# A transformer decoder layer on one core: the ends of the context patches for all batches in one pass, decay matrices for four batches at a time

## The edit

The ends of all batches are placed in one pass ahead of the loop. Each end is split into a high and a low digit (its token number divided by 16, and the remainder); both become one-hot rows for all 48 columns at once, and three matmuls with 256 columns count the ends of all batches, (batch, high digit) on the partitions. VectorE masks and reduces that, clamps it to 1 and scans along the 16 low digits; one matmul adds what lies in earlier high digits. The result (112 x 16) is stored to DRAM and loaded back onto all partitions as `ends` for 16 x 112 tokens. In the loop, once in four slots, VectorE makes the plugs of four batches (448 columns), TensorE multiplies them by `depool` in one matmul and ScalarE copies four matrices out in one activation. `hits_of`, the hit sum, the sign and the scan for each batch are gone.

```diff
 CAND = 2 ** ROUND_BITS - 1
+TA = T // RD
 DV = 4
...
         "ones": np.ones((128, 128)),
-        "iota_t": np.broadcast_to(t, (PC, T)),
+        "iota_r": np.broadcast_to(np.arange(RD), (PC, RD)),
+        "own_b": p[:T, None] // TA == np.arange(B)[None, :],
+        "before_a": (p[:T, None] // TA == p[None, :T] // TA) & (p[:T, None] < p[None, :T]),
         "depool": depool,
...
         "before_e": same_e & (p[:, None] < p[None, :]),
-        "iota_r": np.broadcast_to(np.arange(RD), (T, RD)),
         "batch": np.broadcast_to(np.arange(BE) // E, (T, BE)),
...
+def group(b):
+
+    return b // STEP + 1 if isinstance(b, int) else b // STEP + 1
+
+
 def slots(eng, slot):
...
         place = sb("place", [PC, 3, PCH * B])
-        hit = sb("hit", [PC, STEP, PCH, T], BF16)
-        is_end = sb("is_end", [T, T])
-        ends = sb("ends", [T, T])
-        plug = sb("plug", [T, 2, T])
+        slot_of = sb("slot_of", [PC, PCH * B], I32)
+        high = sb("high", [PC, PCH * B], I32)
+        low = sb("low", [PC, PCH * B], I32)
+        is_high = sb("is_high", [PC, PCH, B, TA], BF16)
+        is_low = sb("is_low", [PC, PCH, B, RD], BF16)
+        own_hits = sb("own_hits", [T, B, RD])
+        hit_count = sb("hit_count", [T, RD])
+        is_end = sb("is_end", [T, RD])
+        ends_row = sb("ends_row", [T, RD], BF16)
+        ends_at = sb("ends_at", [T, RD], BF16)
+        before_ab = sb("before_ab", [T, T], BF16)
+        ends = sb("ends", [T, B, T], BF16)
+        plug = sb("plug", [T, STEP, T])
...
         hp = sb("hp", [T + 1, STEP, D])
-        dep = sb("dep", [T + 1, 2, T])
+        dep = sb("dep", [T + 1, STEP, T])
         logit = sb("logit", [T, STEP, E])
...
             sp.dma_start(b2r[:], bcast(b2.rearrange("e d -> (e d)"), T)).then_inc(ld_b2, 16)
+            sp.wait_ge(ends_ready, 1)
+            sp.dma_start(ends_d, ends_at[:]).then_inc(st_ends, 16)
+            sp.wait_ge(st_ends, 16)
+            sp.dma_start(ends[:].rearrange("p b t -> p (b t)"), bcast(ends_d.rearrange("a r -> (a r)"), T)).then_inc(ld_ends, 16)
             for s in range(EU):
...
                     act.activation(xnT[:, p].rearrange("p k t -> p (k t)"), tp[0][:, 0:KD * T], ACT.Copy).then_inc(xnT_ready, 1)
-                if has(k - 1):
-                    p = (j + 1) % 2
-                    act.wait_ge(dep_full, k)
-                    act.activation(dep[0:T, p, :], tp[1][0:T, 0:T], ACT.Copy).then_inc(dep_ready, 1)
+                if has(k - 1) and j == 1:
+
+                    act.wait_ge(dep_full, group(k - 1))
+                    need(act, xa_full, k - 1)
+                    act.activation(dep[0:T].rearrange("t j n -> t (j n)"), tp[1][0:T, 0:STEP * T], ACT.Copy).then_inc(dep_ready, 1)
                 if has(k):
...
                     act.activation(kT[:, p].rearrange("p c t -> p (c t)"), tp[1][:, 2 * T:4 * T], ACT.Copy).then_inc(kT_ready, 1)
-                if has(k):
-
-                    act.wait_ge(ends_full, k + 1)
-                    act.activation(is_end[:], tp[0][0:T, 0:T], ACT.Sign).then_inc(ends_read, 1)
                 if has(k + 1):
...
+            def count_ends():
+
+                pe.wait_ge(hit_ready, 1)
+                for c in range(PCH):
+                    last = pe.matmul(sc[2][0:T, 0:B * RD], is_high[:, c].rearrange("p b a -> p (b a)"),
+                                     is_low[:, c].rearrange("p b r -> p (b r)"), start=(c == 0), stop=(c == PCH - 1))
+                last.then_inc(ends_full, 1)
+                pe.wait_ge(row_ready, 1)
+                pe.matmul(sc[3][0:T, 0:1], before_ab[:], ends_row[:, RD - 1:RD], start=True, stop=True).then_inc(offset_full, 1)
+
             def slot(k, j):
...
                     sum_lengths()
+                if isinstance(k, int) and k == 0:
+                    count_ends()
                 if has(k - 1):
...
                     last.then_inc(wo_full, 1)
-                if has(k - 1):
-
-                    need(pe, plug_ready, k)
-                    pe.matmul(tp[1][0:T, 0:T], const("depool"), plug[:, (j + 1) % 2, :], start=True, stop=True).then_inc(dep_full, 1)
+                if has(k - 1) and j == 1:
+
+                    need(pe, plug_ready, group(k - 1))
+                    pe.matmul(tp[1][0:T, 0:STEP * T], const("depool"), plug[:].rearrange("t j n -> t (j n)"),
+                              start=True, stop=True).then_inc(dep_full, 1)
                 if has(k + 1):
...
                     need(pe, kT_ready, k)
-                    need(pe, dep_ready, k)
+                    if j == 1:
+                        need(pe, dep_ready, group(k - 1) if has(k - 1) else 0)
                     flip(tp[1], qn[:, j % 2], KD)
                     flip(tp[1][:, KD * T:], phi[:, j % 2, D:2 * D], KD).then_inc(tqk_full, 1)
-                if has(k):
-
-                    need(pe, hit_ready, k + 1)
-                    need(pe, xnT_ready, at_most_all(k + 2))
-                    need(pe, x1nT_ready, k - 1)
-                    for c in range(PCH):
-                        last = pe.matmul(tp[0][0:T, 0:T], ones_b[0:PC, 0:T], hit[:, j, c, :], start=(c == 0), stop=(c == PCH - 1))
-                    last.then_inc(ends_full, 1)
                 if has(k + 1):
...
                     need(pe, sm_ready, k * 4)
+                    if isinstance(k, int) and k == 0:
+                        pe.wait_ge(ends_ready, 1)
                     need(pe, logit_read, k - 2 + HEAD if not isinstance(k, int) or k >= 2 else 0)
...
                             need(pe, xnT_ready, at_most_all(k + 2))
-                            need(pe, ends_read, at_most_all(k + 1))
                             flip(tp[0], xn[:, 1, (j + 3) % STEP], KD).then_inc(t2_full, 1)
...
                             need(pe, kT_ready, at_most_all(k + 1))
-                            need(pe, dep_ready, at_most_all(k))
                             flip(tp[1], xr[:, (j + 2) % STEP, 0:D], KD).then_inc(t3_full, 1)
...
                     p = (j + 1) % 2
-                    need(pe, dep_ready, k)
                     need(pe, hp_ready, k)
-                    pe.matmul(mm[1][0:T, 0:D], dep[:, p, :], hp[:, (j + 3) % STEP, :], start=False, stop=True).then_inc(xa_full, 1)
+                    pe.matmul(mm[1][0:T, 0:D], dep[:, (j + 3) % STEP, :], hp[:, (j + 3) % STEP, :], start=False, stop=True).then_inc(xa_full, 1)
...
-            def hits_of(b, j):
-
-                dve.tensor_tensor(hit[:, j], const("iota_t").rearrange("p (c t) -> p c t", c=1).to_broadcast([PC, PCH, T]),
-                                  place[:, 2].rearrange("p (b c) -> p b c", c=PCH)[:, b, :].rearrange("p (c a) -> p c a", a=1).to_broadcast([PC, PCH, T]),
-                                  ALU.is_equal).then_inc(hit_ready, 1)
+            def ends_of_patches():
+
+                wide = "p (c b) -> p c b"
+                link(dve.tensor_scalar(slot_of[:].rearrange(wide, c=PCH), place[:, 2].rearrange("p (b c) -> p c b", c=PCH), FAR, -FAR, ALU.min, ALU.max))
+                dve.tensor_scalar(high[:], slot_of[:], 4, None, ALU.arith_shift_right)
+                dve.tensor_scalar(low[:], slot_of[:], RD - 1, None, ALU.bitwise_and).then_inc(digits_ready, 1)
+                dve.wait_ge(digits_ready, 1)
+
+                def one_hot(dst, digit_of, n):
+                    return dve.tensor_tensor(dst.rearrange("p c b n -> p (c b) n"), digit_of[:].rearrange("p (m n) -> p m n", n=1).to_broadcast([PC, PCH * B, n]),
+                                             const("iota_r")[:, 0:n].rearrange("p (m n) -> p m n", m=1).to_broadcast([PC, PCH * B, n]), ALU.is_equal)
+
+                one_hot(is_high[:], high, TA)
+                one_hot(is_low[:], low, RD).then_inc(hit_ready, 1)
+
+            def ends_before_tokens():
+
+                dve.tensor_copy(before_ab[:], const("before_a"))
+                dve.wait_ge(ends_full, 1)
+                dve.tensor_tensor(own_hits[:], sc[2][0:T, 0:B * RD].rearrange("p (b r) -> p b r", b=B),
+                                  const("own_b").rearrange("p (b r) -> p b r", r=1).to_broadcast([T, B, RD]), ALU.mult).then_inc(own_ready_b, 1)
+                dve.wait_ge(own_ready_b, 1)
+                dve.tensor_reduce(hit_count[:], own_hits[:].rearrange("p b r -> p r b"), AX.X, ALU.add).then_inc(count_ready_b, 1)
+                dve.wait_ge(count_ready_b, 1)
+                dve.tensor_scalar(is_end[:], hit_count[:], 1.0, None, ALU.min).then_inc(end_ready, 1)
+                dve.wait_ge(end_ready, 1)
+                dve.tensor_tensor_scan(ends_row[:], const("ones")[0:T, 0:RD], is_end[:], 0.0, ALU.mult, ALU.add).then_inc(row_ready, 1)
+                dve.wait_ge(row_ready, 1)
+                dve.wait_ge(offset_full, 1)
+                dve.tensor_tensor(ends_at[:], ends_row[:], sc[3][0:T, 0:1].to_broadcast([T, RD]), ALU.add).then_inc(ends_ready, 1)
+
+            def plugs_of(b):
+
+                if isinstance(b, int) and b == 0:
+                    dve.wait_ge(ld_ends, 16)
```

(34 more changed lines are left out.)

## The computation

```python
bidx = jnp.cumsum(patch_lens, axis=1) - 1
boundary_mask = jnp.zeros((bsz, seqlen), dtype=jnp.int32)
boundary_mask = boundary_mask.at[jnp.arange(bsz)[:, None], bidx].set(1)
# s: scan of the patches along the rows with a constant decay
depool = s.reshape(bsz, plen, D_MODEL)
plug = jnp.clip(jnp.cumsum(boundary_mask, axis=1) - 1, 0, plen - 1)
depool_out = depool[jnp.arange(bsz)[:, None], plug]
return depool_out + h
```

## Where the time went without the edit

| | before |
|---|---|
| time, median of 3 runs (lowest, highest) | 372.07 us (371.88, 376.24) |
| profiled execution: its own time, its span | 372.88 us, 370.4 us |
| TensorE matmuls busy | 293.3 us, 79% |
| VectorE busy | 279.5 us, 75% |
| ScalarE busy | 183.1 us, 49% |
| GpSimd busy | 161.0 us, 43% |
| chain that ended last | PE 51%, DVE 23%, POOL 8%, issue 7%, ACT 6% |

### Its profile

How to read it: one execution, slowest core, us unless ns; L and a number is a source line. 1 busy time by engine, 2 the same in 40 slices (tenths; PEclk the granted TensorE clock), 3 DMA queues, 4 the chain that set the end, 5 groups by cost and what they waited for, 6 DMA issues and landing times.

```text
span 370.4 us, 7172 instructions
## 1 busy us (share of the span) xinstructions
PE 293.3 (79%) x2253; PEld 221.3 (60%) x2253; DVE 279.5 (75%) x772; ACT 183.1 (49%) x495; POOL 161.0 (43%) x214
## 2 busy tenths in 40 slices
PE   2497999999999999999998541113189999999993
PEld 1144556566566665666665420102189999999992
DVE  2758899899998999989988527775528777887761
ACT  2124355355444554444554224570057887778960
POOL 2214575456644566545655200000522576554443
PEclk9859999999999999999999855555569999999998
DMA  7998001110111101110000000000114887777522
GB/s 231 275 325 281 0 14 52 53 40 12 51 50 50 29 21 50 50 50 19 31 27 26 25 27 14 0 1 0 29 50 143 249 222 205 254 216 217 135 27 25
DMA packets 23441, 33.09 MB, mean 89 GB/s; under 512 B 2441, under 2 KB 18573, under 8 KB 23309
## 3 DMA queue, kind: packets, MB, share of 16 engines
q1 hardware_dynamic: 20572, 29.08, 25.7%
q0 software_dynamic: 2848, 3.75, 5.7%
HBM read 27.26 MB, written 5.56 MB: 89 GB/s over the span
## 4 chain that ended last, share of the span: by engine, by line
PE 51%; DVE 23%; POOL 8%; issue 7%; ACT 6%; DMA 2%; POOLq 1%; DVEq 0%; ACTq 0%
POOL rot L435 5%; PE sc L799 4%; PE sc L801 4%; PE sc L800 4%; PE mm L726 4%; PE mm L813 4%; PE mm L815 4%; PE mm L814 4%; DVE phi L1010 3%; PE sc L734 3%; DVE hits L1053 3%; PE mm L654 3%; PE mm L739 3%; PE mm L674 3%; ACT neg L530 3%
## 5 line engine op out<-in xcount | busy, mean ns | idle before, releaser
L475 POOL DMA_INDIRECT out<-yo,idx x16 | 33.2, 2077 | 45.3 <-DVE yo L1141 43.1
L419 POOL TENSOR_SCALAR spread<-mv 112x1 f32<-112x1 f32 x48 | 13.8, 287 | 86.1 <-DVE mv L905 85.0
L461 POOL DMA_INDIRECT xg<-rows,idx x16 | 19.7, 1234 | 50.4 <-DVE idx L1106 44.3
L799 PE MATMUL sc<-x_hi,w_hi 128*128 128x224 f32 x128 | 36.2, 283 | 1.3 <-DVE x_lo L1114 1.3
L1133 DVE TENSOR_TENSOR h_lo<-h_raw,h_hi 128x448 fp32r<-128x448 f32 x32 | 20.0, 625 | 22.1 <-ACT h_hi L584 22.0
L813 PE MATMUL mm<-w_hi,h_hi 128*112 128x256 f32 x128 | 36.5, 285 | 0.0
L800 PE MATMUL sc<-x_lo,w_hi 128*128 128x224 f32 x128 | 36.1, 282 | 0.0
L801 PE MATMUL sc<-x_hi,w_lo 128*128 128x224 f32 x128 | 36.1, 282 | 0.0
L815 PE MATMUL mm<-w_hi,h_lo 128*112 128x256 f32 x128 | 35.8, 280 | 0.0
L814 PE MATMUL mm<-w_lo,h_hi 128*112 128x256 f32 x128 | 35.8, 280 | 0.0
L1005 DVE TENSOR_TENSOR sm<-sc,tab 112x448 f32<-112x448 f32 x64 | 35.5, 613 | 0.2
(11 more groups left out here) (181 smaller groups left out, 807.5 us busy)
## 6 DMA issues: line engine op xcount, KB each, us to landing
w1s<-w SPq DMA_DIRECT2D x8, 1024.0 KB, 6.7
w2s<-w SPq DMA_DIRECT2D x8, 1024.0 KB
cx<-ctx_patches SPq DMA_DIRECT2D x16, 224.0 KB, 2.8
rows<-xr SPq DMA_DIRECT2D x16, 115.5 KB, 1.9
out<-xs SPq DMA_DIRECT2D x16, 112.0 KB, 2.5
xs<-x SPq DMA_DIRECT2D x3, 448.0 KB, 8.1
b2r<-b SPq DMA_DIRECT2D x1, 896.0 KB, 11.4
wqkv<-wqkvT SPq DMA_DIRECT2D x1, 768.0 KB, 5.5
```

The costliest lines, as they stand in the source:

```text
L475: pool.indirect_dma_start(out_rows, bass.IndirectOffsetOnAxis(ap=idx[:, h, e:e + 1], axis=0), yo[:, e % EU, h, :], None, compute_op=ALU.ad ...
L799: pe.matmul(got, w1_hi[:, s, d, f], x_hi[:, s, t], start=(d == 0), stop=False)
```

## Expected

A ring of waits through TensorE's projections and the rotation on VectorE, GpSimd and ScalarE sets the slot. Ahead of the loop +5.1 us (+1.6 and +3.5), in it -2.6: together +2.5, 374.5 us, range 370.5 to 379.

## On the chip

New time over old: 1.0099, so slower.

| | before | after |
|---|---|---|
| time, median of 18 executions (lowest, highest) | 372.80 us (371.54, 376.67) | 377.54 us (376.12, 379.08) |
| ratio to before, 95% interval | | 1.0099 [1.0068, 1.0129] |
| profiled execution: its own time, its span | 372.88, 370.4 us | 376.82, 374.4 us |
| TensorE matmuls busy | 293.3 us | 293.0 us |
| VectorE busy | 279.5 us | 265.2 us |

The kernel became slower by about 1%. Executions of one kernel lie on more than one level here (those of the kernel before at 371.1 to 373.5 and at 374.3 to 377.0 us), so medians of many executions are compared, a ratio leaves out executions more than 1.5% above the fastest of the same kernel, and a profile shows one execution.

What follows compares the result with a forecast made beforehand.

Steps and rivals of the forecast that it cites:

- the two main terms: Ahead of the loop the added pass costs +5.1 us; in the loop the lighter slots give -2.6 us.
- The loop, forecast -2.6 us: Over 16 batches, three slots in four lose 0.35 us each and every fourth is 0.4 us longer: -2.6 us.
- a ring of waits: Mid-loop, key sum to projection product on TensorE, then rotation through VectorE, GpSimd, ScalarE, VectorE and back, sets the 11.73 us slot.
- that became idle time: In the loop, the VectorE time freed by the change mostly becomes idle time; no size given.
- The one-hot comparisons, forecast +1.6 us: Before phi, three short operations and two one-hot comparisons, 336 and 768 wide, replace one comparison of 0.51 us: +1.6 us.
- TensorE's stand in the first batch's slot, forecast +3.5 us: In slot 0 TensorE waits before the first projection product for VectorE's work through the scan, 4.3 us instead of 0.8: +3.5 us.
- the rival of a slow clock for a further slot: After standing in slot 0 TensorE stays slow another slot, some 5 us more, 380 us; no separate chance given.
- The store and the reload of the ends: Ahead of the loop, the store and reload should land before the first plug; no time added.

## Looking back

### Why the prediction was right, and where it missed

The forecast was 374.5 us, a little slower, with a range up to 379; the kernel took 377.54 us (372.80 before). The direction and the two main terms held. The forecast added 5.1 us ahead of the loop and took 2.6 off in it; the profiled executions show 4.01 and 2.05, and besides 3.08 us in the last slots and -1.04 behind them, for which the sum had no term. That the time lies in the range is partly luck, as these errors have opposite signs.

**Main cause.** The change moves work out of a loop in which little of it was in the way, and puts a serial pass ahead of the loop, where every step is waited for. In the traces the pass delays the key sum of the first batch's slot by 4.01 us (31.24 to 35.25), and the loop gives back 2.05 us. With the pass added to the kernel before, and its loop left alone, it took 378.93 us, 1.0141 of the kernel before; with the new loop and no pass it took 370.13 us, against 372.96 for the kernel before beside it. On top, TensorE's clock now falls one slot earlier at the end of the loop, 3.08 us in the profiled executions.

**The loop, forecast -2.6 us: right.** The forecast took a ring of waits through TensorE's projections and the rotation on three other engines, and counted only what left TensorE's part of it: 0.35 us in three slots of four, and in the fourth a wide depool product of 0.75 us instead. Measured: 11.25 to 11.44 us in three slots (the last one 11.08) instead of about 11.7, 12.03 in the fourth, the wide product 0.75 to 0.76 us, and -2.05 us over the 14 slots between the first and the last key sum. The forecast counted 16 slots; by its own amounts 14 with four wide ones are -1.9. VectorE had 10.9 us less to do between 60 and 190 us (107.64 instead of 118.53), and that became idle time, as forecast.

**The one-hot comparisons, forecast +1.6 us: right, a little large.** The first key sum came 1.57 us later, but 0.14 us of that had been lost before these operations began (17.44 instead of 17.30 us), so they cost 1.44: from their start to the next operation it is 1.95 us where the one comparison took 0.51.

**TensorE's stand in the first batch's slot, forecast +3.5 us: right at the point where it was placed, too large at the end.** From the first key sum to the first projection product it is 5.53 us instead of 2.02, so the stand costs 3.51. Together with the comparisons it put that product at 25.57 instead of 20.49 us, 5.08 later against a forecast of 5.1. By the key sum of that slot 1.07 us of it was made good: 0.54 since the clock came up in the middle of the slot (between 29 and 30 us) and the last projection product took 1.17 instead of 1.71 us, 0.28 since the hit sum had gone from there, the rest in the other products. So the rival of a slow clock for a further slot did not occur. What the stand is worth hangs on the clock: with the offset matmul moved behind the projection product that had waited for it, the key sum came 1.47 us earlier in one profiled execution, where the clock came up between 29 and 30 us, and 3.22 us earlier in another (with the last slots' products put back as well), where it came up between 23 and 24 us. The store and the reload of the ends (1.4 and 4.2 us to landing) held up nothing: the reload was issued at 27.3 us, the first plug was made at 35.1.

**The step that missed: that the last slots stay as they were.** The sum had no term for them. They lost the hit sums and depool products on TensorE like all slots, and there TensorE already waits for VectorE and ScalarE. In the profile of the changed kernel TensorE was busy for 2.10 of the 4 us from 199 to 203 us, and then the granted clock fell from 1.00 to 0.50 for the rest of slot 15, whose products took 1.98, 2.40 and 1.04 us instead of 1.05, 1.31 and 0.63. In the kernel before it was busy for 2.45 of 4 us at that place, and the clock held until the slot was through. Two pairs of kernels show that the missing products matter:

| kernel | without these products | with them |
|---|---|---|
| before | 375.87 us | 372.53 us |
| after | 377.54 us | 374.85 us |

In each pair the kernel with more matmuls is faster, by 3.3 and 2.7 us (375.87 is the median of four executions only, the others of ten or more). A third pair, with TensorE's stand in the first slot mostly removed, has medians of 376.45 and 372.44 us, but the ratios to the kernel before, 0.9986 and 0.9999, show no difference, so it is not counted.

The missing products are neither needed nor enough for an early fall. With the pass added to the kernel before, all products in place and 2.44 of 4 us busy, the clock fell early in the profiled execution. With the new loop and no pass, the products missing and 2.10 of 4 us busy, it held in the profiled execution, and the stretch from the last key sum to the probabilities took 27.73 us, as in the kernel before; with the pass and the same 2.10 us it fell, and the stretch took 30.81. So the medians show that the products make the early fall rarer, and what decides in a single execution stays open; the pass and the moment at which the last slots are reached are not ruled out. The Trainium skill says on its page "TensorE: Matmul & The Clock Gate", under "What's actually happening", that a monitor sets the clock "based on how busy the PE has been recently", and that the window it watches runs freely and does not start anew with a kernel. The two pairs agree with the first; the second would fit 2.10 of 4 us with the clock held in one kernel and lost in another, but no run here shows where that window lay.

The last 1.04 us of the account comes back behind the loop: the first expert's products reach the full clock some 3.4 us after they begin (275.34 us) in the profiled execution of the changed kernel, and some 4.7 us after (270.64) in that of the kernel before. Two profiles do not show that the change has to do with it.

### What to carry to other kernels

Work done once for all batches can be cheaper in engine time (VectorE was busy 265.2 instead of 279.5 us here) and still lose when it moves from the shadow of a loop to a serial stretch ahead of it: cost the removal by the ring of waits that sets the slot, and the addition by every step and hand-over on the chain. A matmul in the middle of TensorE's stream that waits for a long answer held up what stood behind it here (the first projection product began 5.08 us later), so place such a matmul as late as its reader allows. When TensorE's work is cut, look at the places where it is already half idle, such as the drain of a pipeline, and compare the granted clock there, not only in the loop.

### What the runs showed of the hardware

The clock's fall did not need a long stand of TensorE. In the changed kernel its longest wait in the 5 us ahead of the fall (between 203 and 204 us) was 1.1 us, and it was at work when the clock went from 1.00 to 0.50; in the kernel before it stood for 4.05 us from 206.8 us on with the clock still at 1.00 until 210 us. With the same 2.10 of 4 us busy ahead of that place, and a longest wait of 1.1 us as well, the clock stayed at 1.00 in the kernel with the new loop and no pass. And with nine small matmuls taken out of TensorE's last slots (six hit products, three depool products) the median of the kernel before rose from 372.53 to 375.87 us (four executions).
